# Moving two P transposes behind the gate transposes, and exchanging the banks of the other two

### What is the reference?

```python
# x: 32 sequences of 32 tokens, 512 features; all float32
y = x @ W.T + b + 2 * (x @ A[slot]) @ B[slot]            # per-sequence adapter
q, k, v = y @ Wq, y @ Wk, y @ Wv                         # 32 query heads, 8 key heads of 16
q, k = rope(q), rope(k)
P = softmax(causal(q @ k.T) / 4)
x = x + (P @ v) @ Wo                                     # attention
h = x @ W2.T + 0.5 * (x @ A2[label]) @ B2.T              # per-sequence labeler
gates = softmax over the top 2 of 4 logits h @ router.T
x = x + 4 * sum over e of gates[e] * (h @ A[e].T) @ B[e].T
```

### Which lines change?

On TensorE, the first two P^T of group 2 move from between the two `kv_tile` products of group 3 to behind the gate transposes of group 1, ahead of `delta(1, ...)`. ScalarE copies the gate transposes first and those two P^T after them. VectorE makes both gate rows of group 1 before `q_sine(3, 1)`. In groups 0 to 2 the third P^T goes to XB and the fourth to YB, where before it was the other way round; the waits follow: in groups 1 and 2 the third waits for the first `finish` of the group before and the fourth for the second, and the wait for the copies of the first two P^T goes from the third to the fourth. The second half of `delta(1)`, in YB, waits for the copies of group 2's first two P^T.

```diff
@@ ScalarE's list (the same exchange of XB and YB in groups 0 and 1)
             gate_exp(1, slice(0, TT))
             q_swap(3, 1)
+            mgT_copy(1, slice(0, TT), XB)
             pt_copy(2, 0, ZB)
             pt_copy(2, 1, YB)
-            mgT_copy(1, slice(0, TT), XB)
             v_copy(3)
             kT_copy(3)
-            pt_copy(2, 2, YB)
-            pt_copy(2, 3, XB)
+            pt_copy(2, 2, XB)
+            pt_copy(2, 3, YB)
@@ VectorE's list
             gate_rows(1, 0)
+            gate_rows(1, 1)
             q_sine(3, 1)
-            gate_rows(1, 1)
             k_sine(3)
             k_cosine(3)
             mgT_low(1, slice(0, TT), XB)
@@ p_transposes(g, j, dst)
                 if 0 < g < G - 1 and j >= 2:
-                    pe.wait_ge(fin_sb, TT * g)
-                if j == 2:
+                    pe.wait_ge(fin_sb, TT * (g - 1) + j - 1)
+                if j == 3:
                     pe.wait_ge(pt_sb, PAIRS * g + 2)
+                elif j == 2 and g == G - 1:
+                    pe.wait_ge(pt_sb, PAIRS * g + 1)
@@ delta(g, half, dst)
+                if g == 1 and half:
+                    pe.wait_ge(pt_sb, PAIRS * (g + 1) + 2)
@@ TensorE's list (the same exchange of XB and YB in groups 0 and 1)
             kv_tile(3, 0)
-            p_transposes(2, 0, ZB)
-            p_transposes(2, 1, YB)
             kv_tile(3, 1)
             mid_transpose(1, 0, XB)
             mid_transpose(1, 1, XB)
+            p_transposes(2, 0, ZB)
+            p_transposes(2, 1, YB)
             delta(1, 0, XB)
             delta(1, 1, YB)
             k_transposes(3)
-            p_transposes(2, 2, YB)
-            p_transposes(2, 3, XB)
+            p_transposes(2, 2, XB)
+            p_transposes(2, 3, YB)
             scores(3, 0)
```

More of the change, by code:

```diff
@@ L493, in _ @@
             kT_copy(1)
-            pt_copy(0, 2, YB)
-            pt_copy(0, 3, XB)
+            pt_copy(0, 2, XB)
+            pt_copy(0, 3, YB)
             ctx_high(0, 0, ZB)
@@ L513, in _ @@
             mgT_copy(0, slice(0, TT), XB)
-            pt_copy(1, 2, YB)
-            pt_copy(1, 3, XB)
+            pt_copy(1, 2, XB)
+            pt_copy(1, 3, YB)
             ctx_high(1, 0, ZB)
@@ L1365, in _ @@
             k_transposes(1)
-            p_transposes(0, 2, YB)
+            p_transposes(0, 2, XB)
             y_base(2, 1)
             scores(1, 0)
-            p_transposes(0, 3, XB)
+            p_transposes(0, 3, YB)
             adapter_in(2)
@@ L1397, in _ @@
             scores(2, 0)
-            p_transposes(1, 2, YB)
-            p_transposes(1, 3, XB)
+            p_transposes(1, 2, XB)
+            p_transposes(1, 3, YB)
             y_base(3, 1)
```

### Where does the old version spend its time?

How to read it: one execution, slowest core, us unless ns; L and a number is a source line. 1 busy time by engine, 2 the same in 40 slices (tenths; PEclk the granted TensorE clock), 3 DMA queues, 4 the chain that set the end, 5 groups by cost and what they waited for, 6 DMA issues and landing times.

```text
span 149.5 us, 4538 instructions
## 1 busy us (share of the span) xinstructions
PE 139.5 (93%) x1712; PEld 128.7 (86%) x1712; DVE 98.6 (66%) x237; ACT 69.7 (47%) x142; POOL 61.0 (41%) x67
## 2 busy tenths in 40 slices
PE   6996999999999999999999999999968989899991
PEld 6995899979989999899999999999966779678651
DVE  0634827756859670889678784986983699646472
ACT  3713977720364952361487424356654233632140
POOL 0732002373631578372501992477318168500000
PEclk9999999999999999999999999999997899999999
DMA  4988999235622122311121532420234933133125
GB/s 130 357 247 222 363 425 373 65 88 154 218 46 46 40 98 96 121 28 40 44 66 36 135 122 77 134 53 0 81 112 127 333 110 107 42 116 112 37 80 201
DMA packets 23174, 19.72 MB, mean 132 GB/s; under 512 B 14402, under 2 KB 19010, under 8 KB 22898
## 3 DMA queue, kind: packets, MB, share of 16 engines
q1 hardware_dynamic: 22066, 17.75, 37.6%
q10 hardware_dynamic: 896, 1.51, 3.2%
q0 software_dynamic: 192, 0.20, 0.4%
HBM read 11.84 MB, written 3.15 MB: 100 GB/s over the span
## 4 chain that ended last, share of the span: by engine, by line
PE 70%; DMA 11%; DVE 6%; SPq 5%; issue 3%; ACT 1%; POOLq 1%; POOL 1%; DVEq 0%
PE bank L1026 42%; PE bank L1058 11%; DMA Wqn<-wo 7%; PE bank L1039 6%; PE bank L1136 6%; DMA Wqn<-wq 3%; PE bank L1091 2%; PE bank L1296 1%; SPq L174 1%; PE bank L1288 1%; SPq L177 1%; SPq L175 1%; DVE Wql L687 1%; DVE cTl L720 1%; DVE x L854 1%
## 5 line engine op out<-in xcount | busy, mean ns | idle before, releaser
L568 POOL TENSOR_TENSOR sm<-sm,mx 128x512 f32<-128x512 f32 x16 | 17.2, 1075 | 25.1 <-DVE mx L743 25.1
L339 ACT COPY qx<-bank 32x512 f32<-32x512 f32 x32 | 18.5, 578 | 11.8 <-PE bank L1136 8.9
L596 POOL TENSOR_TENSOR qr<-qkc,qks 128x512 f32<-128x512 f32 x8 | 10.6, 1335 | 20.7 <-DVE qkc L756 12.1
L563 POOL TENSOR_TENSOR ex<-ex,ri 128x512 f32<-128x512 f32 x16 | 17.1, 1072 | 4.6 <-DVE ri L749 4.6
L738 DVE TENSOR_TENSOR sm<-bank,mixed 128x512 f32<-128x512 f32 x16 | 10.6, 678 | 12.2 <-PE bank L1026 11.5
L411 ACT ACTIVATE ex<-sm 128x512 f32<-128x512 f32 x16 | 10.0, 632 | 16.8 <-POOL sm L568 16.7
L1058 PE MATMUL bank<-xTh,WTh 128*128 128x256 f32 x64 | 16.2, 286 | 0.0
L1058 PE MATMUL bank<-xTl,WTh 128*128 128x256 f32 x64 | 15.9, 279 | 0.0
L1058 PE MATMUL bank<-xTh,WTl 128*128 128x256 f32 x64 | 15.8, 277 | 0.0
L339 ACT COPY PT<-bank 128x512 f32<-128x512 f32 (+1 forms) x17 | 9.4, 578 | 11.7 <-PE bank L1039 11.6
L1026 PE MATMUL bank<-cTh,Woh 128*128 128x256 f32 x48 | 13.6, 283 | 0.6 <-DVE cTl L720 0.6
(11 more groups left out here) (137 smaller groups left out, 389.3 us busy)
## 6 DMA issues: line engine op xcount, KB each, us to landing
RS<-RL SPq DMA_DIRECT2D x32, 136.0 KB, 2.0
out<-x SPq DMA_DIRECT2D x7, 256.0 KB, 2.6
xF<-xt SPq DMA_DIRECT2D x6, 256.0 KB, 4.4
Wn<-w SPq DMA_DIRECT2D x1, 1024.0 KB, 8.6
Wqn<-wo SPq DMA_DIRECT2D x1, 1024.0 KB, 11.2
Vbd<-vd SPq DMA_DIRECT2D x16, 64.0 KB, 2.1
x<-small SPq DMA_DIRECT2D x1, 904.0 KB, 10.2
A<-la SPq DMA_DIRECT2D x28, 32.0 KB, 2.1
```

Source lines behind the costliest of these rows:

```text
L339: return nc.scalar.copy(dst, src)
L563: nc.gpsimd.tensor_tensor(ex[:, j], ex[:, j], ri[:, j, :, None].broadcast_to((P, 2 * NG, T)), ALU.mult).then_inc(normed, 1)
L568: nc.gpsimd.tensor_tensor(sm[:, j % 2], sm[:, j % 2], mx[:, j, :, None].broadcast_to((P, 2 * NG, T)), ALU.subtract).then_inc(shifted, 1)
L596: nc.gpsimd.tensor_tensor(qr[:, :, s, :].rearrange("p s h t -> p h s t"), qkc[:, s].rearrange("p h (s t) -> p h s t", t=T), qks[:, s].rear ...
```

### How fast was the old version?

| what | value |
|---|---|
| time, median of 3 runs | 149.91 us (149.65 to 150.16) |
| the profiled execution's own time | 151.19 us |
| its span | 149.5 us |
| TensorE matmul (PE) | 139.5 us, 93% |
| VectorE (DVE) | 98.6 us, 66% |
| ScalarE (ACT) | 69.7 us, 47% |
| GpSimd (POOL) | 61.0 us, 41% |
| chain that ended last | PE 70%, DMA 11%, DVE 6%, SP queue 5% |

### What was expected?

TensorE was taken to bound the kernel. A 1.0 us gain from scores starting earlier, plus 0.9 us at about one half if the clock stays up, made 1.0 to 1.9 us: 148.5 us predicted, between 147.7 and 149.4.

### Faster or slower?

About level: a run takes 0.45% less time than it did.

| | kernel before | changed kernel |
|---|---|---|
| median of 9 executions, same chip | 149.66 us (149.32 to 150.16) | 149.17 us (148.79 to 149.63) |
| ratio | | 0.9955, 95% interval 0.9933 to 0.9977 |
| the profiled execution's own time | 151.19 us | 149.35 us |
| its span | 149.5 us | 147.6 us |

The kernel is faster by 0.45%, which is 0.67 us by the ratio and 0.49 us by the two medians. The two profiled executions differ by much more: 1.9 us of span. The profiled execution of before took 151.19 us, above every one of its nine timed ones. So the first pair of traces shows the change together with something that, by their times, these nine executions did not have.

A forecast was written before the change was run, and what follows sets the result against it.

The forecast's parts named there:

- a gain of 1.0 us: Group 3's scores on TensorE would start near 114.1 us instead of 115.15, handed on by masks, contexts and Wo product.
- The second gain of 0.9 us: Group 3's scores would take about 1.1 us at full clock instead of 2.08; 0.9 us more, chance about one half.
- the prediction's condition: For the further 0.9 us in group 3's scores: shorter, more scattered TensorE stalls must keep the clock up; about one half.
- The slower way: Gaps before output product and scores lower the clock later, costing over 1.0 us, ending near 150.5 us; slower 0.05.
- The 0.70 us goes.: TensorE's stall before group 2's third P^T vanishes, as it needs only the first of two additions; P^T end over 1 us earlier.
- The output product about 0.3 us earlier.: VectorE loses its 0.21 us wait for the kv product and some order slack, so TensorE's output product comes about 0.3 us earlier.
- some order slack: Unsized VectorE time saved besides the 0.21 us kv wait, together bringing the output product about 0.3 us earlier.
- VectorE decides when the stall ends.: TensorE's 1.15 us stall before the output product mostly stays; the moved P^T only reorder work, VectorE sets its end.
- Groups 0 and 1.: No TensorE stall stands at the exchanged banks in these groups, so nothing changes there.

### Why the time fell by 0.5 us, and where the prediction was wrong

**The main cause.** The changed kernel is faster because VectorE and GpSimd reach the end of their lists for group 3's queries and keys half a microsecond earlier. Two things do it together. With two of group 2's P^T moved behind it, TensorE's second kv product of group 3 starts its last matmul 0.85 us earlier, so VectorE doesn't wait for it. With both gate rows of group 1 made first, VectorE comes to the keys earlier still: the second row partly fills a pause of 0.12 us in which VectorE waited before for ScalarE's copies of the queries (108.64 to 108.76 us in a second trace of the kernel before), and the transposed gates are copied before VectorE wants them.

All distances are counted from VectorE's first step of group 1's gate weights, and those of the kernel before come from that second trace, at full clock. The key products (the keys times the sine) start after 2.65 us instead of 3.15, and the scores of group 3 after 7.20 us instead of 7.72. That is 0.52 us, beside 0.49 us between the medians. Either half of the move gives little, by one trace each: without the early gate rows the scores came 0.10 us earlier, and with the early gate rows alone 0.01. With both halves and without the exchange of banks they came 0.51 us earlier, and the kernel's ratio was 0.9957, against 0.9955 of the whole change.

**The direction and the range held; the size did not.** The prediction was 148.5 us, from a sum of 1.0 to 1.9 us; 149.17 us was measured. The gain of 0.5 to 0.7 us lies below the whole sum. That the time still lies in the range is in part luck: the range reached 0.5 us above the slow end of the sum (149.91 - 1.0 = 148.9 us), and nine executions of the kernel before had a median of 149.66 us, not 149.91.

**The step that failed: scores from 115.15 to 114.1 us, "a gain of 1.0 us".** The start point was taken from an execution in which TensorE's clock had fallen. At 0.58 of full speed the eight P^T took 1.78 us; the second trace of the kernel before, at full clock, has 1.10 us, and its scores start at 114.62. Of the 1.0 us, about 0.6 (8.31 - 7.72 us after the gate weights' first step) was the clock, not the waits. The prediction counted the clock as a second term of 0.9 us with an even chance, and did not see that it also sat in the first. The end point agrees with the changed trace, 114.16, by two misses that cancel: the key block came 0.5 us earlier and not 0.3, and the scores start 0.17 us after its end, which the prediction had at nothing.

**The second gain of 0.9 us.** Between the two first traces it is there: the scores take 1.16 us instead of 2.08, and the clock reads 1.00. But the second trace of before has 1.16 us too, with the same stalls ahead of it. The low clock comes in some executions of the kernel before only. In a later round nine of its 47 had a mean granted clock of 0.977 to 0.989, with a median of 151.61 us beside 149.97 us of the other 38. That makes 0.3 us on the mean of the 47, and little on a median.

Whether the change keeps the clock up is not settled. None of its nine executions was below 0.996, but at a rate of nine in 47 that would happen by chance with about 0.15 (an estimate, 38/47 to the ninth power). None of 36 executions with the exchange alone, the move alone or the whole change with a shorter key block was below 0.996 either, in the round of those 47. That speaks for the prediction's condition, that shorter and more scattered stalls keep the clock up, and no run separates the stalls from the rest. That the traced execution was no ordinary one was to be seen before: its own time, 151.19 us, stood 1.28 us above the 149.91 us of the timed ones.

The Trainium skill says of the slow matmuls at a kernel's start (TensorE: Matmul & The Clock Gate, "What's actually happening"): "And it's run-variable". Here it is the middle of a kernel that differs, with a granted clock of 0.58 in one trace and 1.00 in another in the same stretch.

**The slower way.** The prediction feared that the new gaps would lower the clock later, over the contexts and the product with Wo. They did not: in the trace of the changed kernel the clock reads 1.00 in every stretch from 113.4 to 147 us.

**"The 0.70 us goes."** It goes, and is worth nothing by itself. With the exchange of banks alone the P^T ended 0.42 us earlier, a wait of 0.45 us for GpSimd's key block stood before the scores, and these came 7.71 us after the gate weights' first step instead of 7.72. The prediction named GpSimd as the new limit, but not that at full clock it held the scores just as late before the change: there the key block ends at 114.45 us and the P^T at 114.59, and scores that wait for the block start 0.16 to 0.17 us after it.

**"The output product about 0.3 us earlier."** The direction was right and the size low: the output product came 0.52 us earlier (3.97 instead of 4.49 us after the gate weights' first step), as the key products ahead of it came 0.50 us earlier. With the gate rows left in their old order the key products started after 2.86 us instead of 3.15, as VectorE no longer stood 0.21 us waiting for the kv product. The other 0.21 us, down to 2.65, came with the order of the gate rows, which the prediction called "some order slack". This term was the whole gain that the medians show.

**"VectorE decides when the stall ends."** Held: the wait before the output product still ends with `mgT_low`, after 0.59 us instead of 1.15. That halving is no gain by itself, since the two P^T that stood ahead of it now fill it.

**Groups 0 and 1.** The prediction expected nothing from the exchange there, and nothing shows: TensorE waits at no P^T before 106 us in the trace of the changed kernel or in either trace of before.

**GpSimd is the limit that is left.** With the first key block of group 3 made for two sequences of four, the scores came 0.42 us earlier still; by the trace some 0.3 us of that was lost again behind them, and the time did not tell the two kernels apart.

### What carries over to other kernels?

Compare the profiled execution's own time with the timed median before summing from its rows. If it stands a per cent above, find the rows that are long for that reason (here P^T and scores at a clock of 0.58 and 0.52) and price them at full clock, or the sum counts as sure a gain that only some executions can give. A mean granted clock noted for every execution tells how many those are. And where a stall of the busiest engine is taken away, look for the engine that finishes at the same moment: of two limits that lie on top of each other, lifting one gave 0.01 us here, and moving VectorE's work, on which both hang, gave 0.51.

### What was not expected of the hardware?

The clock fell after short stalls, in one of two traced executions of one kernel. In the first trace of before, TensorE was busy 0.27 us of 1.40 and then, after 1.08 us of work in 1.10, 0.34 us of 1.00; in the next stretch the granted clock was 0.58. In the second trace the same stretches were busy 0.34 of 1.40 and 0.39 of 1.00 and the clock stayed at 1.00. So the idle time alone does not say whether the clock falls. By the mean granted clock it fell in nine of 47 executions of that kernel, which took 151.61 us in the median, 1.6 us more than the others.

The first of VectorE's four small gate products of group 1 takes three and a half times as long as the others. The row of these products in the changed kernel, with the least, the median and the greatest duration in ns:

```profile
L842 DVE SCALAR_TENSOR_TENSOR mg<-mid,gr,gw x4: 271/272/945, 107.5 to 108.8; 128x64 f32<-128x64 f32 x4
```

The four begin at 107.55 us, while GpSimd's sum for the queries runs from 107.12 to 108.41 us, and 945 ns from 107.55 is 108.50, just behind its end. The Trainium skill (SBUF — State Buffer, "Who interferes with whom") has a rule for it: "A DVE instruction with two SBUF inputs contends with a GpSimd instruction that reads SBUF". The trace agrees in its times, 945 ns beside 271. In the four stretches of this trace in which a pair of these products runs beside no GpSimd instruction (from 77.51, 79.11, 132.87 and 133.86 us), the pair takes 0.47 to 0.48 us. No run here moved the GpSimd sum away from this one.
